# A graph-transformer layer: the projections and the linear attention move from a stage of their own into the edge iterations

**Trace summary.** The page is one execution under the profiler, slowest core; times in us unless marked ns, Lnnn a source line. Parts: engine busy times, 40 slices in busy tenths (PEclk is TensorE's granted clock), DMA queues, the critical chain, the costliest instruction groups (busy, mean ns, idle before and its releaser), DMA issues.

```text
span 2413.0 us, 57447 instructions
## 1 busy us (share of the span) xinstructions
PE 1973.0 (82%) x18755; PEld 1639.0 (68%) x18755; DVE 1645.8 (68%) x3955; ACT 932.7 (39%) x2128; POOL 1373.4 (57%) x1483
## 2 busy tenths in 40 slices
PE   6996776777777677777768999999999999961697
PEld 4665555566665566656656888888888888851466
DVE  6886777777766676667653677677666767656664
ACT  6883222222222222222215565555556565620231
POOL 4665666666777777777743455455545554530412
PEclk9998888888999999999988999999999999985799
DMA  3334555555555555555540010111011101110300
GB/s 115 113 114 130 162 179 181 168 180 161 152 148 153 146 152 147 151 148 152 147 120 1 23 43 26 43 39 41 29 43 39 39 30 42 41 63 26 116 21 28
DMA packets 167954, 232.50 MB, mean 96 GB/s; under 512 B 40113, under 2 KB 129969, under 8 KB 167904
## 3 DMA queue, kind: packets, MB, share of 16 engines
q0 software_dynamic: 40816, 112.57, 16.0%
q1 hardware_dynamic: 112976, 106.46, 14.1%
q10 hardware_dynamic: 14112, 12.85, 1.7%
HBM read 181.66 MB, written 50.12 MB: 96 GB/s over the span
## 4 chain that ended last, share of the span: by engine, by line
PE 50%; DMA 11%; issue 10%; DVE 8%; POOL 8%; ACT 2%; DVEq 1%; SPq 1%; ACTq 0%; POOLq 0%
PE ps L1039 22%; POOL arena L605 7%; DMA arena<-gather_table,arena 6%; PE ps L968 6%; PE ps L1022 6%; PE ps L1051 5%; DMA arena<-in_ea 3%; PE ps L1139 3%; PE ps L1152 3%; PE ps L1009 2%; PE ps L948 1%; DMA arena<-in_src 1%; ACT arena L760 1%; PE ps L1067 1%; DVE arena L1294 1%
## 5 line engine op out<-in xcount | busy, mean ns | idle before, releaser
L605 POOL DMA_INDIRECT arena<-gather_table,arena x784 | 756.7, 965 | 286.3 <-issue 216.7
L968 PE MATMUL ps<-arena 128*128 128x128 f16 x6272 | 433.0, 234 | 233.8 <-DVE arena L1294 117.5
L968 PEld LDWEIGHTS ps<-arena 128*128 128x128 f16 x6272 | 401.1, 106 | 308.3 <-DVE arena L1294 154.9
L1039 PE MATMUL ps<-arena,big 128*128 128x256 f16 x4800 | 537.0, 273 | 0.0
L1039 PEld LDWEIGHTS ps<-arena,big 128*128 128x128 f16 x4800 | 470.5, 98 | 60.4 <-issue 0.3
L760 ACT ACTIVATE arena<-ps 128x512 f16<-128x512 f32 x392 | 215.9, 595 | 715.3 <-PE ps L948 687.1
L630 POOL TENSOR_TENSOR arena<-arena 128x512 f32<-128x512 f32 x150 | 202.7, 1351 | 272.8 <-ACT arena L788 267.7
L782 ACT ACTIVATE arena<-ps,arena 128x256 f32<-128x256 f32 x400 | 172.0, 495 | 393.6 <-PE ps L1022 186.6
L1294 DVE SCALAR_TENSOR_TENSOR arena<-ps,arena 128x512 f16<-128x512 f32 x392 | 252.2, 683 | 84.5 <-ACT arena L760 83.0
L1302 DVE TENSOR_TENSOR acc<-ps,acc 128x512 f32 x196 | 134.5, 686 | 189.7 <-PE ps L968 186.1
L948 PE MATMUL ps<-arena 64*128 64x256 f32 x1568 | 211.5, 389 | 0.0
(11 more groups left out here) (182 smaller groups left out, 2680.3 us busy)
## 6 DMA issues: line engine op xcount, KB each, us to landing
arena<-in_ea SPq DMA_DIRECT2D x196, 128.0 KB
arena<-gather_table,arena POOLq DMA_INDIRECT x784
chosen_rows<-arena SPq DMA_DIRECT2D x48, 256.0 KB, 2.3
arena<-in_wall SPq DMA_DIRECT2D x16, 512.0 KB, 5.1
split_weights<-arena SPq DMA_DIRECT2D x16, 512.0 KB
arena<-in_x SPq DMA_DIRECT2D x49, 128.0 KB, 2.1
xn_rows<-arena SPq DMA_DIRECT2D x49, 128.0 KB, 1.9
gather_table<-arena SPq DMA_DIRECT2D x49, 128.0 KB, 1.7
```

The costliest lines, as they stand in the source:

```text
L605: g.indirect_dma_start(xg[:, e, :], None, table, bass.IndirectOffsetOnAxis(idx[:, e:e + 1].bitcast(mybir.dt.uint32), 0))\
L968: i_ = mm(psS[j % 2][:, c * W:(c + 1) * W], rows, oh[j % 2][:, e, :], start=e == 0 and part == 0, stop=e == GE - 1 and part == 1)
L1039: i_ = mm(pZ[b][:, k * NW:(k + 1) * NW], w2[:, a_, c * H + j * P:c * H + (j + 1) * P], aT1[:, b_, c * NW:(c + 1) * NW], start=c == 0 and a ...
```

**Starting point.**

| what | value |
|---|---|
| median of 3 runs | 2412.81 us (2408.49 to 2412.87) |
| profiled execution, its own time | 2414.85 us |
| its span in the profile | 2413.0 us |
| PE busy | 1973.0 us (82%) |
| VectorE (DVE) busy | 1645.8 us (68%) |
| GpSimd (POOL) busy | 1373.4 us (57%) |
| ScalarE (ACT) busy | 932.7 us (39%) |
| mean granted TensorE clock | 0.931 |

**Computes.**

```python
xn = layernorm(x)
# graph network: messages over the edges, summed by destination
e   = relu(edge_attr @ ee_w1 + ee_b1) @ ee_w2 + ee_b2
agg = segment_sum(xn[src] + e, dst)            # and one self loop for each node
h   = (1 + eps) * xn + agg
gnn = relu(LN(xn + relu(LN(relu(LN(h @ w1 + b1)) @ w2 + b2)) @ w3 + b3))
# linear attention, 8 heads
q, k = elu(xn @ Wq) + 1, elu(xn @ Wk) + 1;  v = xn @ Wv
ctx, ksum = sum_n k_n v_n^T, sum_n k_n         # over all nodes, by head
mix = (q ctx / max(q . ksum, 1e-6)) @ Wproj + bproj
x = x + gnn + mix
x = x + ffn_of_the_top_half(layernorm(x))      # router, top k, gelu network
```

**Modification.** The front now only makes the gather table, in 7 batches of 7 tiles, and the sums in SBUF are cleared there. Keys, values and queries are projected in the first 33 edge iterations: three tiles in every two iterations (`project`), each in pieces placed between the groups. Iteration 33 (`between`) makes the mixing matrix, and the attention of 49 tiles follows from iteration 34 on, one tile with each group of edges (`attend`), with its denominators by head. The preparation of the 16 weight chunks moves to iterations 33 to 48. The edge network's bias is written into PSUM by ScalarE (`seed`) instead of by a matmul, the hidden layer of a group is issued ahead of the iteration's end, and the window sums have one PSUM bank instead of two. The high fp16 part of a transposed tile (`xt[:, 0, :]`), which VectorE wrote before, is written by ScalarE in its slot behind the activations of a group, and VectorE waits for it before it adds the tile to the sums and writes the low part. The large weights are loaded in one go at iteration 47; `bproj` is added on GpSimd in the graph-network stage.

```diff
+    TURN = 3
+    EDGE_ONLY = 14000
+    PAIRS = (NT - 1) // TURN
+    FIN = 2 * PAIRS + 1
+    ATT = FIN + 1
+    DEEP = 3
...
-        psT = [ps[:, b, 0:C] for b in (0, 7)]
-        psKV = [ps[:, 1 + s, :] for s in range(2)]
-        psQ = [ps[:, b, 0:C] for b in (3, 6)]
-        psSum = ps[:, 4, 0:C + CC]
-        psR = [ps[:, 5, :], ps[:, 6, :]]
-        psM = ps[:, 5, :]
-        psH = [ps[:, b, :] for b in (0, 1, 6, 7)]
-        psS = [ps[:, 2 + s, :] for s in range(2)]
-        psD, psO = ps[:, 4, 0:C], ps[:, 5, 0:C]
+        psH = [ps[:, b, :] for b in range(4)]
+        psS = ps[:, 4, :]
+        psC = ps[:, 5, 0:CC * (P + 1)].rearrange("p (a b) -> p a b", b=P + 1)
+        psKV = ps[:, 6, :]
+        psT, psQ = ps[:, 7, 0:C], ps[:, 7, C:2 * C]
+        psR = [ps[:, 6, :], ps[:, 7, :]]
+        psB = ps[:, 5, 0:CC]
+        psCt, psM = ps[:, 7, 0:CC * P].rearrange("p (a b) -> p a b", b=P), ps[:, 6, :]
+        psD, psRc, psO = ps[:, 5, 0:HEADS], ps[:, 7, 0:C], ps[:, 6, 0:C]
...
+        def edge_turns(eng, project, last_project, between, attend, plain):
+            project(0)
+            with eng.Fori(1, PAIRS) as d:
+                project(d)
+            last_project(2 * PAIRS)
+            between(FIN)
+            attend(ATT, 0)
+            attend(ATT + 1, GPT)
+            with eng.Fori(ATT + 2, ATT + NT // GPT) as i:
+                attend(i, GPT * (i - ATT))
+            for i in range(ATT + NT // GPT, NT):
+                m = GPT * (i - ATT)
+                if m < NT + DEEP:
+                    attend(i, m)
+                else:
+                    plain(i)
...
+            for c in range(CC, 2 * CC):
+                g.memset(acc[:, c, :], 0.0).then_inc(s.acc_init, 1)
...
+            def biased(b):
+                pool.wait_ge(s.xn_done, BATCH * (b + 1))
+                g.tensor_tensor(xb[b % 2], xb[b % 2], b2row.unsqueeze(1).broadcast_to((P, BATCH, C)), ALU.add)\
+                    .then_inc(s.xb_done, 1)
+            power(0)
+            for b in range(NBATCH):
+                if b + 1 < NBATCH:
+                    power(b + 1)
+                biased(b)
...
+            def normalize(b):
+                act.wait_ge(s.nm_done, b + 1)
+                ge(act, s.tab_done, b - 1)
+                for k in range(BATCH):
+                    t = b * BATCH + k
+                    a_.activation(xb[b % 2][:, k, :], xs[b % 2][:, k, :], ACT.Identity, bias=rsnm[:, t, 1:2],
+                                  scale=rsnm[:, t, 0:1]).then_inc(s.xn_done, 1)
+            def high(b):
+                act.wait_ge(s.xb_done, b + 1)
+                ge(act, s.tab_stored[b % 2], 16 * (b // 2))
+                a_.activation(tab[b % 2][:, :, 0:C], xb[b % 2], ACT.Copy).then_inc(s.hi16_done, 1)
+            normalize(0)
+            for b in range(NBATCH):
+                if b + 1 < NBATCH:
+                    normalize(b + 1)
+                high(b)
...
+            def seed(j, q):
+                n = q * PPB + j
+                ge(act, s.lo_done, n - 3)
+                a_.activation(psH[j % 4].rearrange("p (a b) -> p a b", b=C),
+                              b1row.unsqueeze(1).broadcast_to((P, PE2, C)), ACT.Copy).then_inc(s.seeded, 1)
...
+                    if j + 2 < PPB:
+                        seed(j + 2, q)
+                    elif ahead:
+                        seed(j + 2 - PPB, q + 1)
                     act.wait_ge(s.hid_done, n + 1)
                     ge(act, s.scat_done, q * GPT + j // 2 - 1)
                     a_.activation(hm[j % 4][:, 0, :], psH[j % 4], ACT.Relu).then_inc(s.hi_done, 1)
...
+                    if j % 2 == 1 and slot is not None:
+                        slot(j // 2)
+            def take_x(t, k, loads):
+                act.wait_ge(s.xk_in[k], 16 * loads)
+                act.wait_ge(s.rsn_done, t + 1)
+                ge(act, s.xT_ready, t)
+                ge(act, s.xn_stored, 16 * t)
+                a_.activation(xn, xk[k], ACT.Identity, bias=rsn[:, 1:2], scale=rsn[:, 0:1]).then_inc(s.kx_done, 1)
+            def take_xT(t):
+                act.wait_ge(s.xT_ready, t + 1)
+                ge(act, s.q_ready, t)
+                a_.activation(xt[:, 0, :], psT, ACT.Copy).then_inc(s.xt_hi, 1)
+            def take_kvq(t):
+                act.wait_ge(s.kv_ready, t + 1)
+                ge(act, s.kq_step, 4 * t)
+                a_.activation(ek, psKV[:, 0:C], ACT.Exp, scale=1 / WS).then_inc(s.ek_done, 1)
+                ge(act, s.ctx_done, t)
+                a_.activation(vs[:, :, 0:P], psKV[:, C:2 * C].rearrange("p (a b) -> p a b", b=P), ACT.Copy,
+                              scale=1 / WS).then_inc(s.v_done, 1)
+                act.wait_ge(s.q_ready, t + 1)
+                a_.activation(eq, psQ, ACT.Exp, scale=1 / WS).then_inc(s.eq_done, 1)
...
+            def project(d):
+                t = TURN * d
+                def slot(r):
+                    if r in (1, 3, 6):
+                        take_xT(t + (1, 3, 6).index(r))
+                    if r == 2:
+                        take_kvq(t)
+                    if r == 4:
+                        take_kvq(t + 1)
+                    if r == 7:
+                        take_kvq(t + 2)
+                    if r == 1:
+                        take_x(t + 1, 1, d + 1)
+                    if r == 4:
+                        take_x(t + 2, 0, 2 * d + 2)
+                    if r == 6:
+                        take_x(t + 3, 0, 2 * d + 3)
+                edges(2 * d, 2 * d, isinstance(d, int) and d == 0, slot=slot)
+                edges(2 * d + 1, 2 * d + 1, slot=lambda j: slot(j + GPT))
...
+                def slot(j):
+                    if live(m + j, 3):
+                        a = m + j - 3
+                        act.wait_ge(s.xm_done, a + 1)
+                        act.dma_start(xm_d[a], xmo[(j + 1) % 2]).then_inc(s.xm_stored[(j + 1) % 2], 16)
+                    if live(m + j, 1):
+                        a = m + j - 1
+                        ge(act, s.xm_done, a - 1)
+                        act.dma_start(xml[(j + 1) % 2], x_rows[a]).then_inc(s.xml_in[(j + 1) % 2], 16)
+                    prep(i, j)
...
+            def load_pieces():
+                act.wait_ge(s.q2_done, NT)
+                act.wait_ge(s.ws_stored, 16 * w_pieces)
+                for dst_, src_ in pieces:
+                    act.dma_start(dst_[:], src_).then_inc(s.wts_in, 16)
...
+            def transposes(t):
+                pe.wait_ge(s.kx_done, t + 1)
+                ge(pe, s.kq_step, 4 * t)
                 for c in range(CC):
-                    i_ = nc.tensor.transpose(psT[sl][:, c * P:(c + 1) * P], xn[sl][:, c * P:(c + 1) * P], ident[:])
+                    i_ = nc.tensor.transpose(psT[:, c * P:(c + 1) * P], xn[:, c * P:(c + 1) * P], ident[:])
                 i_.then_inc(s.xT_ready, 1)
...
+            def project_rows(t):
+                pe.wait_ge(s.xt_step, 2 * (t + 1))
+                ge(pe, s.v_done, t)
+                ge(pe, s.kq_step, 4 * t)
                 for c in range(CC):
                     for a_, b_ in TERMS:
-                        i_ = mm(psKV[sl], xt[sl][:, a_, c * P:(c + 1) * P],
-                                wkv[:, b_, c * 2 * C:(c + 1) * 2 * C],
+                        i_ = mm(psKV, xt[:, a_, c * P:(c + 1) * P], wkv[:, b_, c * 2 * C:(c + 1) * 2 * C],
                                 start=c == 0 and a_ + b_ == 0, stop=c == CC - 1 and (a_, b_) == TERMS[-1])
                 i_.then_inc(s.kv_ready, 1)
-                ge(pe, s.q_done, t - 1)
                 for o in range(CC):
                     for c in range(CC):
                         for a_, b_ in TERMS:
-                            i_ = mm(psQ[sl][:, o * P:(o + 1) * P], wq[:, a_, c * C + o * P:c * C + (o + 1) * P],
-                                    xt[sl][:, b_, c * P:(c + 1) * P],
+                            i_ = mm(psQ[:, o * P:(o + 1) * P], wq[:, a_, c * C + o * P:c * C + (o + 1) * P],
+                                    xt[:, b_, c * P:(c + 1) * P],
                                     start=c == 0 and a_ + b_ == 0, stop=c == CC - 1 and (a_, b_) == TERMS[-1])
...
+            def context(t):
+                pe.wait_ge(s.kq_step, 4 * t + 2)
                 pe.wait_ge(s.v_done, t + 1)
+                first, last = isinstance(t, int) and t == 0, isinstance(t, int) and t == NT - 1
+                if last:
+                    pe.wait_ge(s.const_step, 4)
                 for c in range(CC):
-                    half = slice(c * P, (c + 1) * P)
-                    mm(psSum[:, half], vs[sl][:, half], ks[sl][:, half], start=first and c == 0,
-                       stop=False, skip_group_check=True)
...
-                ge(pe, s.lo_done, n - 2)
-                for h in range(2):
-                    mm(psH[(2 * j + h) % 4], eone[h * ED:(h + 1) * ED, :],
-                       eb1[h * ED:(h + 1) * ED, :, :], start=True, stop=False)
+                pe.wait_ge(s.seeded, n + 2)
                 for e in range(PE2):
```

(263 more changed lines are left out.)

561 lines of the change are left out of this document (225 added, 336 removed).

**Forecast.** The prediction had GpSimd's gathers pace the edge iterations before the change, and priced them afterwards by VectorE's work and waits and a nearly full TensorE. 95 us saved in the front, 77 lost in the edges: 2395 us, range 2325 to 2475.

**After the run.** Faster: a run takes 4.2% less time than it did.

| | before | after |
|---|---|---|
| median | 2411.61 us (4 runs) | 2307.45 us (2306.3 to 2313.44, 4 runs) |
| ratio | | 0.9575, 95% interval 0.9556 to 0.9594 |
| span of the profiled execution | 2413.0 us | 2306.0 us |
| mean granted TensorE clock | 0.931 | 0.954 |

The change took 104 us off. The prediction was 2395 us, with a range down to 2325.

What follows compares the result with a forecast made beforehand.

Steps and rivals of the forecast that it cites:

- The front: Stage ahead of the edge iterations, shortened to the gather table: edges start near 110 us instead of 205, saving about 95 us.
- a batch of seven tiles: In the front: seven batches at some 7 us each, with normalizations of 0.595 us, a wide GpSimd bias and two wide casts.
- forecast start of 110 us: End of the front: the edges were estimated to start at about 110 us, with the destination work behind.
- The edges: Edge iterations, taking in the moved work: about 1125 us instead of 1048, 77 us more.
- an edge iteration with projections: 33 iterations at about 22 us: VectorE's 11.4 us of edge work plus 1.5 tiles of projection and their waits.
- one with attention: 13 iterations with four attention tiles and a weight chunk: VectorE about 22 us busy, TensorE nearly full, 23.5 to 25 us each.
- The wait for ScalarE: In projecting iterations, VectorE waits 2 to 3 us a tile, as ScalarE writes the high part behind two activations.
- the slow iterations of before: Prepared iterations in the kernel before, called slow: 921 matmuls from 240 to 360 us, against 2084 from 960 to 1200 us.

**Why the prediction was wrong.**

The time fell by 104 us and was forecast to fall by 17. The way was right. The sum had two terms, a front that gives 95 us and edge iterations that lose 77; the second one failed.

- **The front, forecast to give 95 us, gave 80.** This is the larger part of the gain: the gathers can start once the table is written, at 122.0 us instead of 202.4. I had put a batch of seven tiles at some 7 us, as if its engines overlapped; the trace shows a serial chain of statistics, power, scale, normalization and two casts, 15.2 us a batch. That the forecast start of 110 us was only 12 us off is partly luck: five of the batches took 76 us where I had counted 35, and all the rest ahead of the first gather 46 where I had counted 75.

- **The edges, forecast to lose 77 us, gave 25** (34 between first and last gather, less 9 in the passage behind). This is the step that failed. I priced an edge iteration with projections at 22 us and one with attention at 23.5 to 25, mainly by VectorE's loop. They took 20.1 and 20.6, the pace at which GpSimd issues 16 gathers: 0.952 us each and 0.30 us between two with projections. That pace was in the trace of before: 682 gathers in 900 us, with 188.4 of the 242.5 us idle between them spent on issue. The moved work fills other engines beside it, and of two loops running side by side the longer one counts. By my own terms the projecting iterations should have kept the gathers' 20 us: VectorE's 11.4 us of edge work, 3.5 of projection and a wait of 2 to 3 us for each of 1.5 tiles are 18 to 19.4 us, and the 22 does not follow from them. With four of 16 gathers left out, a projecting iteration took 18.8 us: the other engines had 1.3 us to spare, and the moved work was free. With attention I forecast VectorE busy for 22 us an iteration; it was 18.7, 91% of the time. Leaving gathers out changed nothing there (20.7 us; GpSimd then waited 58 of 240 us for indices): the move fits with no room left. The total was off as well: 33 iterations at 22 us, 13 at 25 and the other three at 23 are 1120 us, not 1125, and no row gave the 1048 us for before.

- **The wait for ScalarE was sized right and did not lie on the path.** I forecast 2 to 3 us a tile; it is 2.5 us, 122.2 us for the 48 tiles from 140 to 780 us. With the high part written by VectorE again the kernel took 2312.3 us, no different from 2307.5; with 12 gathers of 16 and the same edit it took 2188.5 instead of 2261.1 (one execution each). The wait is paid only when the gathers do not cover it.

- **I read the slow iterations of before wrongly.** That those with a weight chunk took 23.1 us instead of 20.2 I took as the pace of iterations that prepare weights, and carried it over to those behind the change. It was the order in SyncE's DMA queue: the store of a weight chunk waits there for VectorE, and the loads of edge attributes and gather indices stood behind it, so that GpSimd waited 47.3 us for indices. With only these moves put later in the queue the kernel before took 2367.2 us instead of 2412.6, 45 us less. The change places them so as well. Some 45 of the 104 us can thus be had without moving any attention; against that kernel (992.0 us from first to last gather) the changed edges lose 13 us.

- **Those 13 us are mostly one wait, as far as the trace tells.** At iteration 47 ScalarE's queue issues 24 weight loads and two small ones ahead of its activations; the next activation comes 16 us later, and GpSimd waits 12.6 us for indices behind it. Kernel after, three lines in order of time:
```profile
1076.48 15.80 ACTq L844 DMA_DIRECT2D big<-split_weights  x24
...
1093.90 0.60 ACT L747 ACTIVATE ps<-arena 128x512 f32<-128x512 f32 x1 [16.41 <-issue]
...
1107.06 1.25 POOL L630 DMA_INDIRECT arena<-gather_table,arena  x1 [12.61 <-DMA arena<-in_src]
```
  No run took this apart, nor the 9 us more between the last gather and the node network, where the last weight chunk is still split and stored. Nor did a run put the edge network's bias back on TensorE: its 240 matmuls took 47.6 us in before from 580 to 1180 us, an estimated 1.6 us an iteration, which would bring TensorE from 16.9 us of a projecting iteration to some 18.5, still below the gathers' 20.1.

The main cause, then: the edge stage starts 80 us earlier, and since the gathers set its pace it takes the moved projections and attention at almost no price; the new order of the weight moves takes their wait for indices away, 45 us when done alone. Against this stand the 13 us and the 9 us above: 80 + 45 - 13 - 9 is 103 of the 104 us.

**What to carry to other kernels.**

Work moved into a stage that one engine's issue paces is free until another engine's own loop, waits included, reaches that pace; compare the loops and take the longer, do not add. Take some of the pacing work out to see how far below the others lie. When a few iterations of a loop are slow, look at what the pacing engine waits for in them before blaming the extra arithmetic: here a store that waited for its producer held up the loads behind it in the same queue, and moving it was worth 45 us.

**What the runs showed of the hardware.**

- VectorE's product of 128x7 elements with two operands in SBUF took 3.32 us when GpSimd's addition of 128x1792 had begun 0.05 us before it, and ended with it; alone it took 0.17 us. With the product on GpSimd (0.21 us) the kernel got 14 us faster. The Trainium skill, "SBUF — State Buffer", section "SBUF: two separate sides", has the two engines share a pair of ports under an exclusive lock and lets a VectorE operation with two SBUF inputs wait out a GpSimd operation that reads SBUF. The trace agrees: 3.32 us against 0.17. Once an operation with one SBUF input behaved alike: VectorE's sum of 128x7 variances and the epsilon took 2.92 us in the first batch and ended with GpSimd's clearing of the sums, against 0.17 us in the next.
- TensorE ran almost wholly at the upper of its two levels (2.4 GHz) in the projecting iterations: granted clock 0.99 with 83% busy, against 0.86 and 0.94 before with 70% and 75%. In the last 80 us ahead of the node network it was busy for half the time and the granted clock was 0.71; 32 window matmuls took 3.57 us there instead of 1.96, 3 us after TensorE had stood still for 13.4 us; another 32 took 3.38 us right behind 2.5 us of idle time.
